# Attention: the recurrence's products read all 128 rows, with zeros in the rows that do not belong

## The diff under test

The residual r gets one buffer per chunk, three in all, cleared once on GpSimd, so that only the 32 rows of its chunk are ever other than zero. u gets two buffers, one for even and one for odd groups; both are cleared at the start, and each is cleared again on GpSimd when a group's outputs have been read. `earlier` and `solved` (but for the first chunk) then give TensorE all 128 rows of both operands; the output rows and columns are those of before. New waits stand for the clears, for the reuse of r, and for the clearing of u in place of the wait for the outputs.

```diff
@@ -747,8 +747,8 @@
         scm = prod[:, 0:C * C].rearrange("p (i j) -> p i j", j=C)
         xm = sb("xm", [P, 16, 16])
         tt = sb("tt", [P, 2 * NQ, C])
-        r = sb("r", [P, NQ, HD])
-        un = sb("u2", [P, NQ, HD])
+        r = [sb(f"r{n}", [P, NQ, HD]) for n in range(1, NC)]
+        un = [sb(f"u{i}", [P, NQ, HD]) for i in range(2)]
         om = sb("om", [P, 2, GT, DM])
         vm = sb("vm", [P, GT, DM])
         osq = sb("osq", [P, GT, DM])
@@ -759,7 +759,7 @@
 
         names = """ld_w whi wlo masks table bn mv veps rstd mr nmr fin1 fin2 hn tr_done a_hi a_lo
         qkv_done tap0 conv_done silu sq_done ss_mm bm_mm bm_th less bm_ok ss_out small gk_done g_done kq_done gd_done
-        v_tr v_done bcm_done gcm_done acm_done ps_r scm_done tt_done ps1 r_done ps2 u_done o_done
+        v_tr v_done bcm_done gcm_done acm_done ps_r scm_done tt_done ps1 r_done ps2 u_done o_done rest_zero u_zero
         om1 vm1 osq oss osse ors o3 otr o_hi o_lo wo_done x_out""".split()
         S = {n: sem("a_" + n) for n in names}
         SMALL = 7
@@ -844,6 +844,11 @@
                 pool.tensor_tensor(vm[:].rearrange("p t (h d) -> p t h d", h=NHD), v[:, gi * GT:gi * GT + GT, :].rearrange("p t (h d) -> p t h d", h=NHD),
                                    omk[:, gi].unsqueeze(3).to_broadcast([P, GT, NHD, HD]), ALU.mult).then_inc(S["vm1"], 1)
 
+            def clear_u(m):
+
+                pool.wait_ge(S["o_done"], 2 * m + 2)
+                pool.memset(un[m % 2][:], 0.0).then_inc(S["u_zero"], 1)
+
             def out_rstd(m):
                 pool.wait_ge(S["oss"], m + 1)
                 pool.tensor_scalar(osse[:], ossn[:], 1.0 / HD, EPS, ALU.mult, ALU.add).then_inc(S["osse"], 1)
@@ -851,6 +856,10 @@
                 pool.wait_ge(S["o3"], m)
                 pool.tensor_tensor(ors[:], osse[:], half[:].unsqueeze(2).to_broadcast([P, GT, NHD]), ALU.pow).then_inc(S["ors"], 1)
 
+            for n in range(1, NC):
+                pool.memset(r[n - 1][:], 0.0).then_inc(S["rest_zero"], 1)
+            for i in range(2):
+                pool.memset(un[i][:], 0.0).then_inc(S["u_zero"], 1)
             pool.memset(heads[:], 0.0).then_inc(S["masks"], 1)
             pool.memset(causal[:], 1.0).then_inc(S["masks"], 1)
             pool.memset(tcm, 0.0).then_inc(S["masks"], 1)
@@ -873,6 +882,10 @@
                     b = batch_at(s, SPAN + 3 + 4 * gi)
                     if b is not None:
                         v_part(2 * b + gi)
+                for gi in range(2):
+                    b = batch_at(s, SPAN + 5 + 4 * gi)
+                    if b is not None and 2 * b + gi + 2 < NG:
+                        clear_u(2 * b + gi)
                 m = group_at(s, -5)
                 if m is not None:
                     rstd_of(2 * m)
@@ -971,8 +984,8 @@
                 rows = slice(C * n, C * n + C)
                 for j in range(2):
                     act.wait_ge(S["ps2"], 8 * m + 2 * n + j + 1)
-                    act.wait_ge(S["o_done"], 2 * m)
-                    act.activation(un[rows, 8 * j:8 * j + 8, :], W[j][rows, :].rearrange("p (q d) -> p q d", q=8), ACT.Copy).then_inc(S["u_done"], 1)
+                    act.wait_ge(S["u_zero"], m + 1 if m else 2)
+                    act.activation(un[m % 2][rows, 8 * j:8 * j + 8, :], W[j][rows, :].rearrange("p (q d) -> p q d", q=8), ACT.Copy).then_inc(S["u_done"], 1)
 
             def out_squares(m):
                 act.wait_ge(S["om1"], 3 * m + 3)
@@ -1182,10 +1195,13 @@
                 gi = m % 2
                 vq = v[:, gi * GT:gi * GT + GT, :].rearrange("p t (h d) -> p (t h) d", h=NHD)
                 rows = slice(C * n, C * n + C)
+                dve.wait_ge(S["rest_zero"], n)
+                if m >= 1:
+                    dve.wait_ge(S["ps2"], 8 * (m - 1) + 2 * n + 2)
                 for j in range(2):
                     q8 = slice(8 * j, 8 * j + 8)
                     dve.wait_ge(S["ps1"], 6 * m + 2 * (n - 1) + j + 1)
-                    dve.tensor_tensor(r[rows, q8, :], vq[rows, q8, :], W[j][rows, :].rearrange("p (q d) -> p q d", q=8), ALU.subtract)\
+                    dve.tensor_tensor(r[n - 1][rows, q8, :], vq[rows, q8, :], W[j][rows, :].rearrange("p (q d) -> p q d", q=8), ALU.subtract)\
                         .then_inc(S["r_done"], 1)
 
             def mixed(m):
@@ -1389,7 +1405,7 @@
                     if n == 1 and m >= 1:
                         pe.wait_ge(S["om1"], 3 * m - 1)
                     for q in range(8 * j, 8 * j + 8):
-                        last = pe.matmul(W[j][rows, (q % 8) * HD:(q % 8 + 1) * HD], g[0:C * n, gi, q, rows], un[0:C * n, q, :], start=True, stop=True)
+                        last = pe.matmul(W[j][rows, (q % 8) * HD:(q % 8 + 1) * HD], g[:, gi, q, rows], un[m % 2][:, q, :], start=True, stop=True)
                     last.then_inc(S["ps1"], 1)
 
             def solved(m, n):
@@ -1405,9 +1421,12 @@
                     else:
                         pe.wait_ge(S["r_done"], 6 * m + 2 * (n - 1) + j + 1)
                     for q in range(8 * j, 8 * j + 8):
-                        first = v[rows, gi * GT + q // NHD, (q % NHD) * HD:(q % NHD + 1) * HD]
-                        last = pe.matmul(W[j][rows, (q % 8) * HD:(q % 8 + 1) * HD], tt[rows, gi * NQ + q, :], first if n == 0 else r[rows, q, :],
-                                         start=True, stop=True)
+                        o = W[j][rows, (q % 8) * HD:(q % 8 + 1) * HD]
+                        if n == 0:
+                            first = v[rows, gi * GT + q // NHD, (q % NHD) * HD:(q % NHD + 1) * HD]
+                            last = pe.matmul(o, tt[rows, gi * NQ + q, :], first, start=True, stop=True)
+                        else:
+                            last = pe.matmul(o, tt[:, gi * NQ + q, :], r[n - 1][:, q, :], start=True, stop=True)
                     last.then_inc(S["ps2"], 1)
 
             def outputs(m):
@@ -1417,7 +1436,7 @@
                 for j in range(2):
                     pe.wait_ge(S["u_done"], 8 * m + 6 + j + 1)
                     for q in range(8 * j, 8 * j + 8):
-                        last = pe.matmul(W[j][:, (q % 8) * HD:(q % 8 + 1) * HD], kq[:, gi, q, :], un[:, q, :], start=True, stop=True)
+                        last = pe.matmul(W[j][:, (q % 8) * HD:(q % 8 + 1) * HD], kq[:, gi, q, :], un[m % 2][:, q, :], start=True, stop=True)
                     last.then_inc(S["o_done"], 1)
 
             def turn_out(m, h):
```

## The computation

```python
def step(S, inp):
    q_i, k_i, u_i, w_i = inp
    attn_i = q_i @ jnp.swapaxes(k_i, -1, -2) * mask_causal
    u_new = u_i - w_i @ S
    o_i = q_i @ S + attn_i @ u_new
    S = S + jnp.swapaxes(k_i, -1, -2) @ u_new
    return (S, o_i)
# a sequence has 128 tokens, so 4 chunks of 32; u = attn @ v, w = attn @ k_beta
```

## The kernel as it stood

| | before |
|---|---|
| Median of 3 runs | 2124.49 us |
| The profiled execution's own time, and its span | 2121.41 us, 2119.3 us |
| Mean granted TensorE clock (1 is 2.4 GHz) | 0.807 |
| TensorE matmul busy (share of the span) | 1688.9 us (80%) |
| VectorE, ScalarE, GpSimd busy | 1268.5, 866.3, 561.1 us |

### Profiler output for the unedited kernel

One profiled execution on the slowest core, in us unless ns is written; L12 is line 12 of the kernel. 1 busy time (PEld: TensorE's weight loads), 2 busy tenths in 40 slices (PEclk: granted clock), 3 DMA queues, 4 the chain that ended last, 5 costly groups with the idle time before them and its releaser, 6 DMA issues. The chain is left out here.

```text
span 2119.3 us, 34000 instructions
## 1 busy us (share of the span) xinstructions
PE 1688.9 (80%) x11108; PEld 1515.1 (71%) x11108; DVE 1268.5 (60%) x2834; ACT 866.3 (41%) x1508; POOL 561.1 (26%) x624
## 2 busy tenths in 40 slices
PE   2699999999999999999573887398378748555991
PEld 2598889888888889888562776387367648554991
DVE  4466676667766676665356735854673562554775
ACT  2355565555555565554332333033223301332550
POOL 5412231222222222222112113021201301474551
PEclk8799999999999999999875566566557655556996
DMA  5200001000100000000000000000000000425557
GB/s 127 70 1 0 0 11 41 0 0 9 43 1 0 0 1 2 0 0 0 21 1 0 1 1 1 0 1 1 1 1 1 1 1 1 151 93 151 155 152 262
DMA packets 54934, 68.97 MB, mean 33 GB/s; under 512 B 10240, under 2 KB 47872, under 8 KB 54816
## 3 DMA queue, kind: packets, MB, share of 16 engines
q1 hardware_dynamic: 45216, 43.25, 6.8%
q0 software_dynamic: 8448, 23.15, 3.6%
q10 hardware_dynamic: 1152, 1.06, 0.2%
HBM read 42.05 MB, written 25.38 MB: 32 GB/s over the span
## 5 line engine op out<-in xcount | busy, mean ns | idle before, releaser
L599 PEld LDWEIGHTS ACC<-w_w,g_w 128*128 128x128 f32 x3072 | 389.5, 188 | 45.3 <-DVE g_w L457 19.2
L599 PE MATMUL ACC<-w_w,g_w 128*128 128x256 f32 x3072 | 405.5, 282 | 15.3 <-DVE g_w L457 14.9
L585 PE MATMUL MID<-h,w_w 128*128 128x512 f32 x1536 | 404.1, 398 | 11.5 <-DVE h L386 11.5
L311 ACT ACTIVATE g_w<-MID,col 128x512 fp32r<-128x512 f32 x256 | 176.4, 689 | 386.4 <-PE MID L585 379.3
L457 DVE TENSOR_TENSOR g_w<-gfull,g_w 128x512 fp32r<-128x512 f32 x256 | 179.7, 702 | 239.8 <-ACT gfull L312 239.6
L585 PEld LDWEIGHTS MID<-h,w_w 128*128 128x128 f32 x1536 | 270.4, 188 | 59.7 <-DVE h L386 12.2
L192 POOL TENSOR_SCALAR veps<-mv 128x4 f32<-128x4 f32 x64 | 24.5, 382 | 663.7 <-DVE mv L374 663.7
L312 ACT ACTIVATE gfull<-MID,col 128x512 f32<-128x512 f32 x256 | 174.5, 682 | 0.0
L1331 PE MATMUL bk<-a_w,qkv_w 128*128 128x512 f32 x288 | 123.1, 587 | 30.2 <-DVE a_w L1069 25.1
L206 POOL TENSOR_TENSOR x<-x,b_bc (+2 forms) x128 | 132.5, 1064 | 55.1 <-DVE hn L380 55.1
L386 DVE TENSOR_TENSOR h<-full,h 128x512 fp32r<-128x512 f32 x128 | 101.3, 791 | 54.9 <-ACT full L262 51.9
(11 more groups left out here) (238 smaller groups left out, 3035.8 us busy)
## 6 DMA issues: line engine op xcount, KB each, us to landing
xs<-slots SPq DMA_DIRECT2D x80, 129.0 KB, 2.1
st_w<-w SPq DMA_DIRECT2D x8, 1024.0 KB, 7.8
ys<-slot_out SPq DMA_DIRECT2D x16, 512.0 KB, 6.9
gu_w<-wgu SPq DMA_DIRECT2D x16, 256.0 KB, 4.3
out<-x SPq DMA_DIRECT2D x8, 512.0 KB, 7.5
dn_w<-wd SPq DMA_DIRECT2D x16, 128.0 KB, 4.6
slot_out<-y,dest_i POOLq DMA_INDIRECT x80, 2.7
slots<-pad SPq DMA_DIRECT2D x9, 129.0 KB
```

The costliest lines, as they stand in the source:

```text
L311: act.activation(g_w[:, m, HI, :], MID[m][:], ACT.Gelu, bias=column(l, 8 + f)).then_inc(gelu_done, 1)
L585: last = pe.matmul(MID[m][:], w1_w[:, a, h, fs], h2[par][:, b, h, :], start=(i == 0), stop=(i == 5))
L599: last = pe.matmul(o, g_w[:, m, a, tok], w2_w[:, b, f, :], start=(f == 0 and i == 0 and t % 2 == 0), stop=(f == NF - 1 and i == 2), skip_g ...
```

## Forecast, written ahead of the run

It took TensorE, mostly at its lower clock, as the bound in most of the attention. Setting aside a sum of about 60 us, it expected some 25 to 30 us off from mixed stretches: 2097 us, range 2045 to 2128.

## Timing with the edit

New time over old: 0.9725, so faster.

The kernel takes 2061.43 us (median of 4 runs, 2055.04 to 2066.07), against 2123.47 us before in the runs beside it: a ratio of 0.9725, with a 95% interval of 0.9692 to 0.9759, so 62 us less. The profiled execution took 2055.04 us, its span is 2053.3 us, and the mean granted clock went from 0.807 to 0.852.

A forecast was written before the change was run, and what follows sets the result against it.

The forecast's parts named there:

- Where TensorE is the bound: Most of the attention: TensorE busy 48.4 of 50 us at the end, 47.4 and 43.7 in the mixed stretches.
- More rows cost nothing directly: Recurrence blocks of 32 instructions: 3.62 us on 96 rows at the lower clock, 1.97 us on 32 rows at the higher.
- The blocks that stand alone stay slow: At the attention's end, recurrence blocks without other work were expected to stay at the lower clock despite more rows.
- The third ground of that step: Full-array products of 64 moving columns ran 7.01 us at the lower level and did not raise the clock.
- The sum that was laid aside: Every slow attention block gaining 1.65 us: 23 plus 46 us, others some 20, waits 30 back; about 60 us, or 2065 us.
- The new waits: In the attention, waits for ScalarE and VectorE were to take 30 us back from the gain.
- The mixed stretches: Attention with projections mixed in: the higher clock kept a little more often, some 25 to 30 us off.
- Clears and buffers: GpSimd: six clears in the loop, each at most 1.9 us, a few at the start; the second buffer only loosens a wait.
- The way to a slower kernel that was named: Clock unchanged, clears delay small GpSimd steps the chain waits for by 1.9 us in each of 8 groups: about 2138 us.

## Review

### Why the prediction had the right sign and less than half the size

**The main cause.** The products of the attention's recurrence now read all 128 rows of TensorE's array, and the chip grants TensorE its higher clock much more of the time: in the attention's last batch, where the recurrence runs alone, 0.83 in place of 0.50 of 2.4 GHz, and in the three batches mixed with projections and other work 0.74 to 0.76 in place of 0.61 or 0.62. With everything of the change kept and only the rows put back, the kernel took 2126.43 us, a ratio of 1.0033 (0.9991 to 1.0074) to the kernel before; with the rows it takes 2061.43 us. The mechanism shown is rows read, then clock, then time; how the chip counts them is not shown.

**Where TensorE is the bound: right for the last batch, too broad for the rest.** The prediction took TensorE as the bound in most of the attention. In the last batch it was busy 61.65 of 63.26 us at 0.50, with next to no gaps, so its clock set the time there. In the mixed batches it was busy 381.0 of 541.0 us, and less busy time there came back only in part as less time. The Trainium skill, "TensorE: Matmul & The Clock Gate", Part 1, says that the gate goes by how busy TensorE has been lately; by that alone the last batch should have run at the higher clock. The trace shows 0.50 at 97% busy before, and 0.83 at 94% after with the same instructions on more rows, so the measurement decides: being busy was not enough here, and rows count.

**More rows cost nothing directly: right.** The 16 products of one step are a block of 32 matmul instructions. It takes 3.62 us at the lower clock on 32, 64, 96 or 128 rows, and 1.97 us at the higher on 32, 96 or 128. The prediction called this the ratio of the clocks; it is 1.84, somewhat under 2. The same page of the Trainium skill says in Part 2 that the time of a weight load goes by the columns and not by the rows; the trace agrees: at the lower clock a load of 32 columns took 170, 171 and 175 ns on 32, 64 and 96 rows, and one of 128 columns 332 ns.

**"The blocks that stand alone stay slow": wrong, and this was the step that failed.** So the last batch was given no gain, and it gave 19.8 us. The step was read off one block of 96 rows in the trace before, which ran at the lower clock for 3.6 us with the clock still low after it, and off the 32 columns, which stay few. But a group had only one block of 96 rows, and this one came right behind a block of 32. With 96 rows in nearly all blocks the clock rose in the second of them and the last batch took 43.47 us, exactly as with 128. With 64 rows in most it stayed at 0.50 for all of the batch (63.13 us), in one profiled execution that was the slowest of five. One block among others of another kind did not tell what a row of such blocks does, and the few columns were no obstacle.

The third ground of that step holds as a reading: the `outputs` products used all 128 rows before the change too, and they did not raise the clock. In the last batch of the kernel before:

```profile
1783.83 7.09 PE L1420 MATMUL bk<-u,kq 128*128 128x64 f32 x32
1790.71 1.06 PE L1430 MATMUL bk<-ident,om 128*128 128x128 f32 x4
```

They ran 7.09 us at the lower clock, and the transposes after them were slow too (1.06 us for four, 0.61 us after the change). So one stretch of full-height products is not enough of itself. They differ from the padded blocks in their 128 columns, and here they came behind blocks of few rows; which of these matters was not tried.

**The sum that was laid aside came near, by luck in its terms.** The prediction also added up what a clock raised everywhere would bring: 69 us from the recurrence's blocks (23 in the last batch, 46 in the others), 20 us from the other products between them, less 30 us of new waits, so 59 us or 2065 us, against 62 us measured. The trace has 86.3 us less busy time (20.7 us in the last batch, 65.6 us in the mixed ones), near the 89 us of the sum. But the blocks gave only 42.9 us of it (15.8 and 27.1 us), since even after the change some of them run at the lower clock. The other products gave about twice the 20 us: `outputs` 18.0 us, the projections 22.6 us, and smaller groups a little. (Instructions overlap somewhat, so the parts add up to slightly more than the whole.) The new waits were 19.7 us and not 30; 12.1 us of them are for ScalarE's normalised input to the projections (37.4 us before, 49.5 us after). Laying this sum aside left a forecast of 27 us.

**The mixed stretches: undersized.** They were to give the whole 25 to 30 us, and gave 46.8 us. Both halves of the recurrence are needed for that: with 128 rows in the product with the earlier chunks alone the kernel took 2092.59 us, in the product with the inverse alone 2105.74 us. By the attention's length in the profiles they save 28.2 and 14.1 us alone and 66.6 us together. The time does not follow the busy time there: 11.6 us less busy (128 rows in the product with the inverse alone) made the mixed batches 0.1 us shorter, 20.9 us (96 rows) 2.2 us, 33.7 us (128 rows in the product with the earlier chunks alone) 15.4 us, and 65.6 us (the change) 46.8 us. Each figure is of one profiled execution.

**Clears and buffers: right.** A clear of 128x1024 takes 0.95 us on GpSimd, half of the 1.9 us that was taken as the bound, the six in the loop 5.7 us in all, and nothing waits for them. The way to a slower kernel that was named (the clears delay the chain) did not happen: with the clears and without the rows each batch had its old length to 0.2 us. Its time was also added up a little low: eight delays of 1.9 us are 15 us, so 2140 us and not 2138.

### What to carry to other kernels

Where TensorE is busy without gaps and the granted clock is still 0.50, look at how many of the 128 rows the products use: here filling the unused rows with zeros cost nothing in TensorE's time and took 62 us off. Keep the rows high in all products of a chain, not in half of them, since the gains of the halves alone (28 and 14 us) fall well short of the 67 us of both. And don't argue from one block that sits among others of another kind: run the whole stretch in the new form before ruling an effect out. Where other work is mixed in and TensorE has gaps, don't count a saving of busy time as a saving of time: with 96 rows, 20.9 us less busy time brought 2.2 us here.

### What was not expected of the hardware

- Zeros count. The added rows of u and r hold nothing but zeros, and the clock rose all the same (0.50 to 0.83 in the last batch).
- Full height is not enough of itself: the `outputs` products of the kernel before, on 128 rows and 128 columns, ran 7.09 us at the lower clock and left it low. What sets them apart was not tried.
- With 96 rows the last batch was as fast as with 128 (43.47 us in both), but the mixed stretches gained only 2.2 us of length for 20.9 us less busy time; with 128 rows they gained 46.8 us for 65.6 us. Why the first part of the busy time brings so little was not tried.
- The higher clock can be lost within a group: with 128 rows in the product with the earlier chunks alone, a wait of 1.78 us was followed by blocks of 3.62 us where the same blocks had taken 1.97 us just before, and the clock did not come back in that group. With 128 rows in both products it stayed high over a wait of 1.65 us at the same step, so the wait alone is not shown to be the cause.
